# Routing weights spread over the expert channels by a matmul of 128 rows in place of 32

**Profile.** The page is one execution under the profiler, slowest core; times in us unless marked ns, Lnnn a source line. Parts: engine busy times, 40 slices in busy tenths (PEclk is TensorE's granted clock), DMA queues, the critical chain, the costliest instruction groups (busy, mean ns, idle before and its releaser), DMA issues.

```text
span 1071.2 us, 16905 instructions
## 1 busy us (share of the span) xinstructions
PE 1037.6 (97%) x6320; PEld 885.0 (83%) x6320; DVE 610.4 (57%) x1741; ACT 416.6 (39%) x1060; POOL 164.5 (15%) x136
## 2 busy tenths in 40 slices
PE   5979999999999999999999999999999999999996
PEld 3669999999999999999998777777777777778875
DVE  6665656556565655656567765544545454545456
ACT  2477343343534334352465554322322242233233
POOL 0002112221221222122131200200210030012000
PEclk9989999999999999999999999999999999999998
DMA  8000000000000000000000200200020001000011
GB/s 302 20 11 20 21 10 21 20 20 10 20 20 10 20 20 20 10 10 1 2 1 1 87 1 1 87 1 1 1 86 0 0 17 68 0 0 1 1 40 39
DMA packets 10681, 27.22 MB, mean 25 GB/s; under 512 B 1297, under 2 KB 3730, under 8 KB 10002
## 3 DMA queue, kind: packets, MB, share of 16 engines
q1 hardware_dynamic: 10642, 26.70, 6.8%
HBM read 24.60 MB, written 2.10 MB: 25 GB/s over the span
## 4 chain that ended last, share of the span: by engine, by line
PE 91%; DVE 5%; ACT 2%; issue 1%; DMA 0%; POOL 0%; SPq 0%; DVEq 0%; ACTq 0%
PE bank L284 72%; PE bank L352 5%; PE bank L433 5%; PE bank L515 3%; PE bank L359 3%; PE bank L297 2%; DVE hh_lo L1115 1%; PE bank L299 1%; DVE stats L873 1%; DVE xs L1093 0%; DMA w_row<-in_aw 0%; DVE hT_lo L930 0%; DVE xs L916 0%; PE bank L316 0%; ACT prob L635 0%
## 5 line engine op out<-in xcount | busy, mean ns | idle before, releaser
L635 ACT ACTIVATE prob<-prob,nbias 128x128 f32<-128x128 f32 x256 | 99.7, 391 | 190.3 <-DVE nbias L979 190.2
L284 PE MATMUL bank<-hT_hi,wm_hi 128*128 128x512 f32 x400 | 158.9, 397 | 0.4 <-ACT silu L724 0.4
L284 PE MATMUL bank<-hT_hi,wm_lo 128*128 128x512 f32 x400 | 157.8, 394 | 0.0
L284 PE MATMUL bank<-hT_lo,wm_hi 128*128 128x512 f32 x400 | 157.4, 393 | 0.0
L1101 DVE TENSOR_TENSOR gated<-bank,silu 128x512 f32<-128x512 f32 x100 | 68.9, 689 | 122.3 <-PE bank L284 113.7
L737 ACT ACTIVATE hh_hi<-hid 128x512 fp32r<-128x512 f32 x88 | 55.6, 632 | 210.8 <-DVE hid L1111 210.8
L789 POOL TENSOR_TENSOR prob<-prob,rinv 128x512 f32<-128x512 f32 x64 | 66.6, 1041 | 383.1 <-DVE rinv L991 383.1
L284 PE MATMUL bank<-wm_hi,hh_hi 128*128 128x256 f32 x400 | 121.9, 305 | 2.0 <-DVE hh_lo L1115 1.9
L284 PE MATMUL bank<-wm_lo,hh_hi 128*128 128x256 f32 x400 | 112.8, 282 | 0.0
L284 PE MATMUL bank<-wm_hi,hh_lo 128*128 128x256 f32 x400 | 112.7, 282 | 0.0
L284 PE MATMUL bank<-hT_hi,w_qk_hi 128*128 128x512 f32 x256 | 111.2, 434 | 0.0
(11 more groups left out here) (142 smaller groups left out, 2233.6 us busy)
## 6 DMA issues: line engine op xcount, KB each, us to landing
raw_m<-in_w_moe SPq DMA_DIRECT2D x5, 2240.0 KB, 8.3
raw_qk<-in_w_att SPq DMA_DIRECT2D x16, 256.0 KB, 3.0
ctx_sb<-in_ctxT SPq DMA_DIRECT2D x4, 512.0 KB, 8.4
xT_sb<-in_xT SPq DMA_DIRECT2D x4, 512.0 KB, 8.9
raw_v<-in_w_att SPq DMA_DIRECT2D x8, 256.0 KB, 3.0
raw_o<-in_w_att SPq DMA_DIRECT2D x8, 256.0 KB, 3.0
out_x<-xn SPq DMA_DIRECT2D x3, 512.0 KB, 2.9
out_x<-xn SPq DMA_DIRECT2D x2, 256.0 KB, 2.2
```

The source lines that it names most:

```text
L284: mm = nc.tensor.matmul(out_ap, stat(a), mov(b), start=first and n == 0, stop=last and n == total - 1, **kw)
L635: ins = nc.scalar.activation(prob[:, b, :], prob[:, b, :], ACT.Exp, bias=nbias[:, b:b + 1], scale=SCALE, accum_out=rowsum[:, b:b + 1])
```

**Old kernel.**

| what | value |
|---|---|
| measured time, median of three | 1078.97 us |
| span of the profiled execution | 1071.2 us |
| TensorE matmuls, busy | 1037.6 us (97%) |
| VectorE, ScalarE, GpSimd, busy | 610.4, 416.6, 164.5 us |
| chain that ended last, TensorE's share | 91% |
| line 515 (spreading matmul) on that chain | 3% |
| 680 to 1049 us: TensorE busy of 369.00 us | 366.88 us, granted clock 1.00 |

**Computes.**

```python
t = h.reshape(-1, d)
probs = jax.nn.softmax(t @ gate_w.T, axis=-1)
topv, topi = jax.lax.top_k(probs, K)                      # K = 6 of E = 16
topv = topv / jnp.sum(topv, axis=-1, keepdims=True)
cw = jnp.zeros((T, E), t.dtype).at[jnp.arange(T)[:, None], topi].add(topv)
g = jnp.einsum('td,eid->eti', t, eg_w)
u = jnp.einsum('td,eid->eti', t, eu_w)
hh = jax.nn.silu(g) * u
routed = jnp.einsum('eti,edi,te->td', hh, ed_w, cw)
shared = jax.nn.silu(t @ sg_w.T) * (t @ su_w.T) @ sd_w.T
out = x + (routed + shared).reshape(b, s, d)
```

**Change tried.**

`cwT` gets 128 partitions in place of 32. GpSimd clears it once, behind the eight unrolled attention steps of the first head pair. ScalarE still writes rows 0 to 31 of it, the first time after a wait on the clearing. The spreading matmul takes all 128 rows of the selection matrix and of `cwT`; rows 32 to 127 of both hold zeros. The selection matrix already lies in memory with 128 rows.

```diff
--- before.py
+++ after.py
@@ -119,7 +119,7 @@
             cw = sb("cw", [P, NT, E], at=early)
             cw_hi = sb("cw_hi", [P, NT, E], F32R, early)
             cw_rows = sb("cw_rows", [P, NT, SELP], at=early)
-            cwT = sb("cwT", [SELP, NT * P], F32R, early)
+            cwT = sb("cwT", [P, NT * P], F32R, early)
 
         with ExitStack() as third:
             for part, w in enumerate((WT, WSPLIT)):
@@ -159,6 +159,7 @@
 
         squared, scale_ready, logit_sbuf, logit_T, gate_split, logit_done, centred, lexp_done, cw_ready, cw_T, cwT_ready, x_outer = sems(
             "squared", "scale_ready", "logit_sbuf", "logit_T", "gate_split", "logit_done", "centred", "lexp_done", "cw_ready", "cw_T", "cwT_ready", "x_outer")
+        cwT_cleared = sem("cwT_cleared")
         wm_hi_ready, wm_ready, g_done, u_done, c_done, d_done, d_half = sems(
             "wm_hi_ready", "wm_ready", "g_done", "u_done", "c_done", "d_done", "d_half")
         silu_ready, gated_ready, hid_ready, hh_hi, hh_lo, acc_added, final_ready, last_scaled, applied = sems(
@@ -512,7 +513,7 @@
                 if not shared(s, last):
                     if not first or s >= 1:
                         pe.wait_ge(hid_ready, weighed(i, s, last))
-                    nc.tensor.matmul(CW_PS[:], wm[0][j][0:SELP, WSPLIT:WT], cwT[:, group_of(g)],
+                    nc.tensor.matmul(CW_PS[:], wm[0][j][:, WSPLIT:WT], cwT[:, group_of(g)],
                                      start=True, stop=True).then_inc(c_done, 1)
                 if not first or j >= 1:
                     if j == 1 and (not first or g >= 1):
@@ -688,7 +689,9 @@
 
             def weight_rows(g):
                 act.wait_ge(cw_T, g + 1)
-                nc.scalar.activation(cwT[:, group_of(g)], R_PS[0:SELP, :], copy).then_inc(cwT_ready, 1)
+                if g == 0:
+                    act.wait_ge(cwT_cleared, 1)
+                nc.scalar.activation(cwT[0:SELP, group_of(g)], R_PS[0:SELP, :], copy).then_inc(cwT_ready, 1)
 
             def expert_weights_high(body, j):
                 act.wait_ge(ld_moe, body * 16 + 16)
@@ -804,6 +807,8 @@
 
             for j in range(STEPS):
                 attention_step(0, j, True)
+            pool.wait_ge(x_scanned, 2 * G)
+            nc.gpsimd.memset(cwT[:].bitcast(F32), 0.0).then_inc(cwT_cleared, 1)
             with pool.Fori(1, PAIRS - 1) as i:
                 for j in range(STEPS):
                     attention_step(i, j, False)
```

**Outcome.** The kernel now needs 3.1% less time.

The kernel became faster: 1044.05 us (median of four runs, 1038.9 to 1044.16) against 1078.64 us before; the ratio is 0.9685 with a 95% interval of 0.9651 to 0.972, which is 34 us. The single times of both kernels fall into groups, near 1073, 1078.7 and 1082.4 us before and near 1039 and 1044 us after, so a difference is read between runs of like groups or inside the stage that changed.

The account below looks back on a forecast made before the run. TensorE, busy 97% of the span, was taken to bound the kernel; 88 spreading matmuls x 0.38 us of excess = 33 us, and 1079 - 33 gives 1046 us, range 1037 to 1058.

Parts of the forecast that it names:

- the price of leaving the full-row form and coming back: Around the 32-row spreading matmul: 0.97 us where neighbours of 128 rows would take 0.59, an excess of 0.38 us.
- The sum: Spreading matmul on TensorE: 88 occurrences x 0.38 us = 33 us; 1079 - 33 gives 1046 us.
- The first body: First body, with routing and transposes between its spreading matmuls: may lose 1 or 2 us of the gain.
- The others: VectorE's hh_lo, in a step adding outputs: 1.3 us of slack before the down projection, 0.9 after shortening by 0.38.
- The clearing: On GpSimd, idle about 5 us between attention pieces, some 480 us before `cwT` is used: adds nothing to TensorE.
- The way to the other side: Gaps come from the hid wait or new operand's weight load and stay: 1079 us; chance of within 1% 0.06.

**Why the prediction was right.**

The main cause of the 34 us is that a matmul of 32 rows between matmuls of 128 rows takes TensorE out of its full-row form and back into it, and each change costs 0.19 to 0.20 us. From the start of the last up matmul to that of the second down matmul the kernel took 0.97 us with 32 rows and takes 0.58 us with 128. The matmul is issued 88 times; from its first start to its last the profile shows 469.3 us before and 435.3 after, 34.0 us less, and the measured times differ by as much (ratio 0.9685, interval 0.9651 to 0.972).

**The excess is for changing the form, not for the columns.** The prediction took 0.38 us as the price of leaving the full-row form and coming back. That held. With the 32-row matmul issued twice in a row, each added one cost 0.22 us, hardly less than an ordinary 512-column matmul, where a price for every 32-row matmul would have been 0.62. With 64 rows the stretch stayed at 0.97 us, and the first start to the last took 469.6 us. With 96 rows it was 0.58 us, and the kernel took 1047.35 us. So the excess doesn't fall with the rows that are added; it is there at 32 and 64 and gone at 96. The Trainium skill, "TensorEngine Tiling (Array Packing)", section "Tiling Modes", lists forms of 32, 64 and 128 rows, and states under its key properties that "Mode switching requires drain". The prices at 64 rows, which is a form of that list, and at 96, which is not and paid none, agree with it.

**What the price consists of.** The prediction left this open. In the ordinary stream each weight load starts one matmul ahead and is covered. At both changes of form it starts with its own matmul, after TensorE's loading had been idle 0.37 and 0.24 us. The two loads last 182 and 188 ns, together 0.37 us, close to the excess of 0.38; but this agreement misleads, for an uncovered load does not hold TensorE up for its whole length. The changed kernel shows one without any change of form, where a gate matmul had waited for `silu` (matmuls, then loads):

```profile
631.56 0.50 PE L285 MATMUL bank<-hT_hi,wm_hi 128*128 128x512 f32 x1
631.90 0.39 PE L285 MATMUL bank<-hT_lo,wm_hi 128*128 128x512 f32 x1
```

```profile
631.56 0.19 PEld L285 LDWEIGHTS bank<-hT_hi,wm_hi 128*128 128x128 f32 x1 [0.30 <-ACT silu L727]
631.67 0.19 PEld L285 LDWEIGHTS bank<-hT_lo,wm_hi 128*128 128x128 f32 x1
```

The next load starts 0.11 us after this one, and the next matmul 0.34 us after, 0.11 more than the ordinary 0.235. At a change of form the next load likewise starts 0.11 us after the uncovered one (803.76 to 803.87 in the kernel before, 803.55 to 803.66 with the matmul issued twice). The other 0.08 to 0.09 us pass before the load starts: at 803.02 to 803.34 us it begins 0.32 us after the matmul in front, where an ordinary one would start after 0.235. With the weights cut to 64 columns, each occurrence became 48 ns cheaper, all of it behind the start of the load; the time ahead of it stayed. So each change of form is about 0.11 us of a load that is not covered and about 0.08 us that pass before the load starts. What fills these 0.08 us was not shown; a drain, as the Trainium skill has it in the sentence quoted above, would look like this. The 64-column weights could also make a form of their own; no run separates this, but a change of columns alone costs nothing at 128 rows: in the changed kernel a matmul of 16-column gate weights starts 0.24 us after the up matmul in front of it (648.84 to 649.08).

**The sum.** 88 times 0.38 us gave 33 us and a time of 1046 us; 34 and 1044.05 were measured. The first body was expected to lose 1 or 2 us of its gain among routing and transposes. Its first 15 spreading matmuls, up to the start of the sixteenth, saved 5.0 us (82.1 before, 77.1 after), where 15 times 0.385 are 5.8: 0.8 us were lost. Two new waits make most of it: at 605.75 and 631.56 us a gate matmul now comes before ScalarE's `silu` is done, starts 0.25 us later than it would, and has its own load uncovered behind that, 0.36 us each time. Where four transposes stand right ahead of the spreading matmul nothing was lost: from the first transpose to the second down matmul it was 1.17 us (642.50 to 643.67) and is 0.79 (644.22 to 645.01).

**The others followed.** In the step that adds the outputs the prediction left 0.9 us between the end of `hh_lo` and the matmul that reads it. In the changed kernel VectorE ended it at 795.09 us, and the matmul began at 796.03. Between the first and the last spreading matmul TensorE waited for `hh_lo` 1.9 us in all before (5 times) and 1.2 us after (2 times), and for `silu` 0.4 and 0.8 us. Apart from the two small waits on `silu` named above, no new wait took the place of the gaps.

**The clearing costs nothing.** It took 1.81 us on GpSimd at 125 us, 459 us before the first use (the prediction said some 480), and GpSimd then still waited 5.08 us for VectorE. With the clearing and the 128-partition tile kept and the matmul put back to 32 rows, the kernel took 1078.64 us, a ratio of 1.0002 (0.9968 to 1.0037) to the kernel before.

**The way to the other side.** It was that the gaps came from the wait on `hid` or from the new operand's load and would stay. The wait stands where it stood and new weights are still loaded, and the gaps are gone. So the wait was not it; and of the load only that it came late at a change of form mattered, not that there was one.

**What to carry to other kernels.**

Where TensorE is the limit, read the cost of a small matmul from start to start, from the one ahead of it to the second one behind, and compare with the same stretch of ordinary matmuls: here the 32-row matmul was charged 0.38 us beyond its columns, half of it for the way back. If its operands can be filled with zero rows until they take the form of their neighbours, the rows cost next to nothing (here 96 of 128 were enough, to within 1.1 us); if not, put the small matmuls next to one another, since the second in a row cost only 0.22 us (shown for two alike, not for different ones). The gain is the number of changes of form saved, so it is worth looking for matmuls that break a long stream many times. And don't take the length of an uncovered load as its price: 0.18 to 0.19 us long, it held the next matmul up by 0.11.

**What was not expected of the hardware.**

The 64-row matmul paid exactly what the 32-row one did (0.97 us), and the 96-row one nothing, though it too uses only a part of the rows. The prediction did not say so; it was put down as a theory before these two runs, against rivals in which the price goes with the rows.

The length of a load goes with its columns and hardly with its rows: 182 ns at 32 rows and 128 columns, 183 at 64 rows, 188 at 96 and 128 rows, and 128 ns at 32 rows and 64 columns. The Trainium skill, "TensorE: Matmul & The Clock Gate", section "Step-by-step: what each phase is for", says that the time scales with the column count and that the row count doesn't matter. These loads agree on the rows but for 5 ns; on the columns they agree in what a load holds up, which was 0.11 us and fell by 0.054 with half the columns, but not in the length that the profile gives it, which fell by the same 54 ns from 182.

Transposes leave a mark as well, without a change in the number of rows. The timeline of TensorE in the changed kernel, where four transposes of the routing weights precede a gate or up matmul:

```profile
582.87 0.60 PE L471 MATMUL bank<-ident,cw_rows 128*32 128x128 f32 x4
583.22 0.48 PE L285 MATMUL bank<-hT_hi,wm_hi 128*128 128x512 f32 x1
583.54 0.39 PE L285 MATMUL bank<-hT_lo,wm_hi 128*128 128x512 f32 x1
```

and the loads of the two matmuls behind them:

```profile
583.20 0.19 PEld L285 LDWEIGHTS bank<-hT_hi,wm_hi 128*128 128x128 f32 x1
583.30 0.19 PEld L285 LDWEIGHTS bank<-hT_lo,wm_hi 128*128 128x128 f32 x1
```

The first matmul behind them lasts 0.48 us, and the next starts 0.32 us later where 0.235 is ordinary. Its load starts with it and not one matmul ahead, so this looks like the price of an uncovered load. Why the load comes late behind transposes was not tried.
